# First feed-forward of a four-layer stack: integer codes through int8, a maximum from distances, and a new order of the steps around them

## The chip, the cores and the metric

One Trainium2 chip, one core. The metric is the device time of one launch in microseconds (us). The engines are named as the profile names them: PE (TensorE), with PEld for its weight loads; DVE (VectorE); ACT (ScalarE); POOL (GpSimd); SP (SyncE), which issues the DMAs.

## What is computed

Four layers, each with an attention over a context of 77 tokens and a feed-forward, on x of 8 batches x 128 tokens x 128 features. All weights and inputs stay in SBUF after the start. The change lies in the first feed-forward (and in what stands beside it in time: keys and values of the second attention, and the ternary weights of the second feed-forward). The first feed-forward, cut to what matters:

```python
def _layernorm(x): return (x - mean(x)) / sqrt(var(x) + 1e-5)     # over the 128 features
def act_fake_quant(x, clip_factor):
    scale = sigmoid(clip_factor) * max(abs(x)) / 127.0            # one maximum over the whole tensor
    return clip(round(x / scale), -128, 127) * scale
def weight_fake_quant(w):
    scale = max(abs(w), axis=1, keepdims=True) / 127.0
    return clip(round(w / scale), -128, 127) * scale
z = _layernorm(x)
h = silu(act_fake_quant(z) @ weight_fake_quant(w_gate).T) * (act_fake_quant(z) @ weight_fake_quant(w_up).T)
x = x + tanh(g_ffn[0]) * (act_fake_quant(h) @ weight_fake_quant(w_down).T)   # 128 -> 352 -> 128
```

The weights of the second feed-forward (512 wide) are `clip(round(w / mean(abs(w))), -1, 1)`.

## The kernel before

Everything is written by hand, one program per engine, with semaphores. The order in each program is the order of execution; there is no scheduler. Tiles have 128 partitions. The 8 batches are worked on in two halves of four (`half(t, g)`), so one half of an activation is 128x512. The hidden layer of 352 is cut into chunks of 128, 128 and 96 rows, so the first feed-forward has six products n = 0 to 5 (half g = n // 3, chunk c = n % 3), each written to two of the four banks of `SBK` (gate and up), used in turn.

Where two instructions on DVE depend on each other, `settle()` waits until the earlier one is done; `step()` counts it.

The first feed-forward on DVE (lines 1207 to 1299), in order:
1. The codes of the gate and up weights: absolute maxima, the inverse (line 1212), a product `WF0q` (line 1216), then rounding by adding and subtracting a large constant, `WF0c` in bf16 (line 1225). PE transposes them (line 1916), and ACT copies them to `WF0T` (line 813).
2. `normalise(1, 0)` writes half 0 of Z; `absmax` over it; the same for half 1 (lines 1221 to 1228); their maximum is `pm` (line 1230). PE spreads `pm` over all partitions (`global_max`, line 1899), and DVE reads it back into `gm` (line 1142). From it come the scale `qs` and its inverse `qi`.
3. PE transposes both halves of Z into the banks `OB`; ACT copies them to `ZT` (line 806). DVE then makes the codes of each half in three passes: times `qi` and at most 127 (line 1243), at least -128 and plus the large constant (line 1245), minus the constant into `ZCT` in bf16 (line 1247).
4. `rounded_wd0()` makes the codes `WD0c` of the down weights and a diagonal `diag` of their scales (lines 1185 to 1194).
5. For n = 0 to 5: PE multiplies (lines 1950, 1951), ACT applies Silu (line 832), DVE forms `H` (line 1257) and its absolute maximum `hm` (line 1260). Product n may start when `H` of n - 2 is there (line 1948), since the bank is then free.
6. The maximum of the six (line 1262) goes through PE again (`global_max(1)`). Meanwhile DVE clamps 1536 columns of the second feed-forward's weights, `WF1r` (line 1264), which ACT had scaled and shifted (lines 817, 842) and now turns to bf16 `WF1c` (line 849).
7. DVE makes the codes of H in two passes for each n (lines 1274, 1280), twelve instructions. ACT subtracts the constant into bf16 `HC` (line 857). PE multiplies by `WD0T` into `OB` (line 1976). DVE adds the result to X (lines 1293, 1296), takes the statistics of the next layernorm and normalises.

ACT, after the six `HC`: a load of the Exp table (line 859), keys `KT3` and values `V3` of the fourth attention (lines 862 to 865), `WF1T` (line 868). PE starts the second attention when `KT3`, `V3` and `WF1T` are there (lines 1998 to 2001), with five filling matmuls ahead of the transposes of Z. `keep_busy(n, bank)` (line 1796) issues n matmuls whose results nobody reads. The keys and values of the second attention (`keys(WK1)`, `values_of(WV1)`, lines 1906, 1925) are made on PE ahead of the six products; ACT evacuates them (lines 810, 822), POOL spreads the keys over the heads (`block_keys`, line 597), and SP places the values by 12 DMAs (line 532), then those of the fourth attention.

Of the kernel before, what the change touches and what calls it, by code (L numbers as in the profile page):

```python
# [15 lines left out]
BF16 = mybir.dt.bfloat16  # L16
ALU = mybir.AluOpType
# [3 lines left out]
P = 128  # L21
# [59 lines left out]
def z_count(l, g):  # L81

    return HB * (2 * sum(k not in PLAIN for k in range(l)) + g + 1)
# [14 lines left out]
def flamingo_stack(nc, x, ctx_in, g_xattn, g_ffn,  # L98
# [4 lines left out]
    with ExitStack() as ctx:  # L103
# [63 lines left out]
        WF0q = SG[:, 0:6 * P].rearrange("p (c d) -> p c d", c=6)  # L167
# [5 lines left out]
        WD0q = SG[:, 6 * P:6 * P + I0]  # L173
# [50 lines left out]
        WF1r = HQ  # L224
        WF1c = sb("WF1c", [P, 12, P], BF16)
# [116 lines left out]
        s_f0_q = signal("f0_q")  # L342
# [104 lines left out]
        s_wf1_round = signal("wf1_round")  # L447
# [5 lines left out]
        s_z_ready = signal("z_ready")  # L453
        s_zc_psum = signal("zc_psum")
# [96 lines left out]
        def _(eng):  # L551
# [23 lines left out]
            v.tensor_scalar(centre[:, :], ident[:, :], -1.0 / P, None, ALU.add).then_inc(s_centre, 1)  # L575
            v.memset(PN[:, :, S:S + 1], 1.0).then_inc(s_pn_ones, 1)
# [37 lines left out]
            eng.wait_ge(s_zct0, 2)  # L614
# [92 lines left out]
        def _(eng):  # L707
# [81 lines left out]
            absolute_sums(1)  # L789
            absolute_sums(2)  # L790
            for g, src in enumerate((TB[1], SBK[3])):
# [16 lines left out]
            for g in range(2):  # L808
                eng.wait_ge(s_kt_psum, g + 1)
                act(half(KT1, g), SBK[g][:, 0:HB * S].rearrange("p (b s) -> p b s", s=S),  # L810
                    ACT.Identity, bias=bk1[:, 0:1]).then_inc(s_kt, 1)
            eng.wait_ge(s_wf0_psum, 1)
            evac(WF0T[:, :, :], TBb[0][:, 0:6 * P].rearrange("p (c d) -> p c d", d=P), s_wf0t)
            z_transposed_for_codes(0, OB)
            eng.wait_ge(s_wf1_scale, 1)
            for k in range(2):
                act(WF1r[:, 512 * k:512 * (k + 1)], WF1[:, 4 * k:4 * k + 4, :].rearrange("p c d -> p (c d)"),
                    ACT.Copy, scale=wscale[:, k:k + 1], bias=ROUND).then_inc(s_wf1_sum, 1)
            eng.wait_ge(s_v_ones, 2)
            for g in range(2):  # L820
# [3 lines left out]
            act(bq1s[:, :], bq1[:, :], ACT.Copy, scale=float(H1.e) ** -0.5).then_inc(s_act_step, 1)  # L824

            for n in range(6):
                g, c = divmod(n, 3)
                r = I0C[c]
                if n == 0:
# [3 lines left out]
                    ACT.Silu, scale=gs0[0:r, c:c + 1]).then_inc(s_silu, 1)  # L833
                if n == 1:
                    eng.wait_ge(s_wf0_psum, 2)
                    evac(WD0T[:, 0:2, :], TBb[1][:, 0:2 * P].rearrange("p (c d) -> p c d", d=P), s_wf0t)
                    evac(WD0T[0:96, 2, :], TBb[1][0:96, 2 * P:3 * P], s_wf0t)
                if n == 2:
                    eng.wait_ge(s_wf0_psum, 3)
                    evac(wd0row[:, :], TB[1][:, 256:256 + P], s_wf0t)  # L840
                if n == 3:
                    act(WF1r[:, 1024:1536], WF1[:, 8:12, :].rearrange("p c d -> p (c d)"),
                        ACT.Copy, scale=wscale[:, 2:3], bias=ROUND).then_inc(s_wf1_sum, 1)
# [22 lines left out]
            for k in range(3):  # L866
                eng.wait_ge(s_wf1_psum, k + 1)
                evac(WF1T[:, 4 * k:4 * k + 4, :],
                     (TBb[0], TBb[1], SBK2b)[k][:, 0:HT].rearrange("p (b d) -> p b d", d=P), s_wf1t)
# [209 lines left out]
        def _(eng):  # L1079
# [105 lines left out]
            def rounded_wd0():  # L1185
                settle()
                step(ts(wd0s[:, :], wd0a[:, :], 1.0 / 127.0, None, ALU.mult))
                settle()
                ts(diag[:, :], ident[:, :], wd0s[:, 0:1], None, ALU.mult).then_inc(s_wf0_code, 1)
# [3 lines left out]
                settle()  # L1193
                ts(WD0c[:, 0:I0], WD0q[:, :], ROUND, ROUND, ALU.add, ALU.subtract).then_inc(s_wf0_code, 1)
# [1203 lines left out]
```

## Time and profile before

| | us |
|---|---|
| three runs | 257.56, 257.75, 254.0 |
| median | 257.56 |
| the profiled execution: its time | 254.18 |
| the profiled execution: its span | 252.0 |
| busy in the span: PE / DVE / ACT / POOL | 211.4 / 190.9 / 137.0 / 73.0 |
| mean granted clock of TensorE | 0.986 |

The span is what the trace covers; 2.2 us of the time lie around it. The profiled execution agrees with the shortest of the three runs; the other two are 3.4 to 3.6 us longer. PE's busy time contains all the filling matmuls, so its 84% says little. The first feed-forward with its surroundings takes the stretch from about 23 to 57 us of the span, and everything after it depends on it through X.

### The profile page before, as it was taken

How to read it: one execution, taken by the hardware profiler on the slowest of the kernel's cores; microseconds unless marked ns; L12 is line 12 of the kernel's file. 1: busy time of each engine (PE TensorE's matmuls, PEld its weight loads, DVE VectorE, ACT ScalarE, POOL GpSimd, SP SyncE). 2: the span in 40 equal slices, each digit the busy share in tenths (PEclk: the TensorE clock that was granted, in tenths of full speed). 3: DMA queues.
4: the chain of work that ended last, by engine and by line, in shares of the span. 5: the costliest groups of instructions: out<-in, count | busy, mean ns of one | idle time of the engine just before them, and what ended most of it. 6: DMA issues, size and time to landing. Idle time of an engine off the chain costs nothing. (4 is left out here: it accounts for less than half of the span.)

```text
span 252.0 us, 4050 instructions
## 1 busy us (share of the span) xinstructions
PE 211.4 (84%) x1433; PEld 149.3 (59%) x1436; DVE 190.9 (76%) x515; ACT 137.0 (54%) x252; POOL 73.0 (29%) x99
## 2 busy tenths in 40 slices
PE   6888858769799967879799788779999999986895
PEld 3664524444698833444489376656678778743375
DVE  3478989996956489997548979959979875566782
ACT  6658654863936655791343544453675676242740
POOL 5144050034399949004302610423020010041000
PEclk9999999999859999999999999999999999999999
DMA  5467122013221000000000000000000000000002
GB/s 159 114 172 181 49 28 27 3 7 18 16 13 9 3 0 0 0 3 0 1 3 0 1 3 0 0 0 3 0 1 3 0 0 3 0 3 0 0 0 83
DMA packets 25874, 5.69 MB, mean 23 GB/s; under 512 B 17806, under 2 KB 25599, under 8 KB 25855
## 3 DMA queue, kind: packets, MB, share of 16 engines
q1 hardware_dynamic: 25855, 5.45, 11.2%
q8 instruction: 11, 0.18, 0.3%
q14 instruction: 8, 0.07, 0.1%
HBM read 4.23 MB, written 0.52 MB: 19 GB/s over the span
## 5 line engine op out<-in xcount | busy, mean ns | idle before, releaser
L1799 PE MATMUL SB<-identb 128*128 128x512 bf16 x125 | 32.4, 379 | 3.1 <-ACT WF1T L711 2.2
L582 POOL TENSOR_SCALAR veps<-meanvar 128x4 f32<-128x4 f32 x12 | 3.9, 324 | 96.0 <-DVE meanvar L1109 96.0
L2060 PEld LDWEIGHTS OB<-VC,HQ 128*128 128x128 f32 x240 | 29.9, 203 | 2.0 <-ACT HQ L711 1.2
L2060 PE MATMUL OB<-VC,HQ 128*128 128x81 f32 (+2 forms) x240 | 30.7, 286 | 0.2
L711 ACT ACTIVATE HQ<-TB 128x512 f32<-128x512 f32 (+1 forms) x36 | 18.8, 526 | 20.6 <-PE TB L2034 20.0
L1337 DVE TENSOR_REDUCE mxu<-SB 128x8 f32<-128x616 f32 x24 | 18.0, 792 | 9.1 <-PE SB L2021 9.1
L1799 PEld LDWEIGHTS SB<-identb 128*128 128x128 bf16 x125 | 11.8, 99 | 12.9 <-issue 4.0
L2034 PE MATMUL TB<-ident,SP 128*128 128x128 f32 x120 | 18.3, 288 | 1.3
L1343 DVE TENSOR_TENSOR SP<-SB,mxu 128x616 f32<-128x616 f32 x24 | 18.0, 790 | 0.0
L1104 DVE TENSOR_REDUCE hm<-H 128x1 f32<-128x512 f32 (+1 forms) x22 | 15.1, 686 | 3.2 <-ACT H L1070 2.6
L2034 PEld LDWEIGHTS TB<-ident,SP 128*128 128x128 f32 x120 | 14.3, 149 | 4.1 <-issue 3.9
L1799 PE MATMUL TB<-identb 128*128 128x512 bf16 x56 | 14.0, 379 | 0.0
L584 POOL TENSOR_TENSOR rstd<-veps,minus_half 128x4 f32<-128x4 f32 x12 | 13.1, 1089 | 1.0
L908 ACT ACTIVATE SP<-SP,rstd 128x616 f32<-128x616 f32 x16 | 12.0, 799 | 0.4 <-DVE SP L1343 0.4
L711 ACT ACTIVATE ZT<-TB 128x512 f32<-128x512 f32 x7 | 4.2, 597 | 14.4 <-PE TB L1808 14.4
L1799 PE MATMUL OB<-identb 128*128 128x512 bf16 x32 | 10.2, 426 | 2.2 <-POOL identb L574 2.2
L600 POOL TENSOR_TENSOR KB<-A,hmask 128x154 f32<-128x154 f32 (+1 forms) x16 | 9.4, 622 | 7.4 <-DVE ZCT L1247 7.4
L2021 PE MATMUL SB<-KB,TMP 32*128 32x154 f32 (+1 forms) x128 | 9.7, 394 | 2.1 <-DVE SP L1343 1.6
L1124 DVE TENSOR_SCALAR Z<-X,meanvar,rstd 128x128 f32<-128x128 f32 x32 | 9.0, 343 | 2.1 <-POOL rstd L584 2.0
L1320 DVE RECIPROCAL rcu<-OB 128x16 f32<-128x16 f32 x12 | 3.0, 252 | 9.1 <-PE OB L2060 9.0
L1118 DVE BATCH_NORM_STATS2 stats<-X 128x6 f32<-128x128 f32 x40 | 8.7, 280 | 1.4 <-DMA X<-in_x 1.2
L1070 ACT ACTIVATE H<-SB,bin,gs 128x512 f32<-128x512 f32 x8 | 6.2, 777 | 5.6 <-PE SB L2350 5.1
(379 smaller groups left out, 514.6 us busy)
## 6 DMA issues: line engine op xcount, KB each, us to landing
X<-in_x SPq DMA_DIRECT2D x2, 256.0 KB, 3.8
C<-in_ctx SPq DMA_DIRECT2D x2, 154.0 KB
WF<-in_L_ffn_w_gate SPq DMA_DIRECT2D x2, 128.0 KB, 2.4
WF<-in_L_ffn_w_up SPq DMA_DIRECT2D x2, 128.0 KB, 2.4
WF<-in_L_ffn_w_gate SPq DMA_DIRECT2D x1, 256.0 KB, 3.0
WF<-in_L_ffn_w_up SPq DMA_DIRECT2D x1, 256.0 KB, 3.4
WF<-in_L_ffn_w_down SPq DMA_DIRECT2D x1, 256.0 KB, 4.0
WIN<-in_L_ffn_W_in SPq DMA_DIRECT2D x1, 256.0 KB
```

The lines of the kernel that those rows point to most:

```text
L584: v.tensor_tensor(rstd[:, b], veps[:, b], minus_half[:, b], ALU.pow).then_inc(s_rstd, 1)
L600: v.tensor_tensor(kb[:, b, :, :], kt[:, b, :].unsqueeze(1).to_broadcast([P, hd.per_quad, S]), mask[:, :].unsqueeze(2).to_broadcast([P, hd. ...
L711: act(dst, src, ACT.Copy).then_inc(name, 1)
L908: act(part, part, ACT.Exp, scale=rstd[:, k:k + 1]).then_inc(s_a_exp, 1)
L1104: return v.tensor_reduce(dst, src, axis, ALU.max, apply_absolute_value=True)
L1124: ts(Z[:, b, :], X[:, b, :], meanvar[:, b, 0:1], rstd[:, b:b + 1], ALU.subtract, ALU.mult).then_inc(s_z_ready, 1)
L1337: step(v.tensor_reduce(most(i), hd.piece_of_scores(SB4, i), AX.X, ALU.max))
L1343: tt(SP[:, u % 2, at:at + PIECE].rearrange("p (j h s) -> p j h s", j=rows, s=S), hd.piece_of_scores(SB4, i), most(i).unsqueeze(3).to_broad ...
L1799: mm(bank_[:, :], identb[:, :], identb[:, :].unsqueeze(1).to_broadcast([P, 4, P]), start=True, stop=True)
L2021: last = mm(SBK[j][:, i * hd.cols:(i + 1) * hd.cols], QT[q, b, :], kb[q, b, :, :].rearrange("p h s -> p (h s)"), start=True, stop=True)
L2034: last = tr(TB[(3 * n + t) % 2][:, (k - k0) * P:(k - k0 + 1) * P], SP[:, u % 2, k * P:(k + 1) * P], ident[:, :])
L2060: last = mm(copies_of(hd, i, at, k), PTT[:, u % 2, i * hd.ch + c, :], vc[:, u * hd.ub + i, c, 0:k].unsqueeze(1).to_broadcast([P, hd.copies ...
```

## The change

Six things are changed together.
- **Codes through int8.** The conversion to int8 on the write rounds and clamps. Where the kernel before used one or two passes with a large constant and a bf16 write, the new one writes int8 once (`WF0q`, `WD0q`, `ZI8`, `WF1q`, `HI8`) and copies to bf16 for PE. For H, DVE makes six int8 passes; ACT copies five of them to bf16, DVE the sixth.
- **Z codes from PSUM.** DVE scales the transposed Z straight from the bank `OB`; ACT's copy to `ZT` is gone from this stage.
- **Maximum from distances.** For half 1 of Z, ACT computes `TMP` = mean - x for each batch, and later `Z` = `TMP` times the token's factor `rstd` (so this half has the opposite sign, and is scaled by `qneg` = -`qi`). DVE takes the absolute maximum of `TMP` per token and batch, and multiplies these four columns by `rstd`.
- **Order on DVE.** `rounded_wd0` stands between the maximum and its return from PE; the copy of `WF0c` and the maximum of the down weights stand in an earlier place; `diag` is made on POOL.
- **Order on PE and ACT.** The keys and values of the second attention are made between the six products instead of ahead of them; ten of the filling matmuls of this stretch are gone (30 to 20); `transpose_wd0` goes from n = 1 to n = 5. On ACT the scaling of `WF1`, and the evacuations of those keys and values, stand between the Silus.
- **Order on ACT behind the codes.** `WF1T`, then `KT3` and `V3`, then the Exp table.

The core of the diff:

```diff
-        WF0q = SG[:, 0:6 * P].rearrange("p (c d) -> p c d", c=6)
+        WF0q = SG[:, 0:192].bitcast(I8).rearrange("p (c d) -> p c d", c=6)
+        HI8 = HQ[:, 0:1024].bitcast(I8)
 # POOL
-            eng.wait_ge(s_zct0, 2)
+            eng.wait_ge(s_wf0_code, 2)
+            v.tensor_tensor(diag[:, :], ident[:, :], wd0s[:, 0:1].to_broadcast([P, P]), ALU.mult).then_inc(s_diag, 1)
             block_keys(H1, KT1, KB1, hmask1, s_kb1, 2)
 # ACT
             absolute_sums(1)
+            for b in range(HB, B):
+                eng.wait_ge(s_ln_aggr, 2 * HB + b + 1)
+                act(TMP[:, b, :], X[:, b, :], ACT.Identity, scale=-1.0, bias=meanvar[:, b, 0:1]).then_inc(s_apart0, 1)
+            eng.wait_ge(s_apart0, HB)
+            eng.wait_ge(s_rstd, 4)
+            for b in range(HB, B):
+                act(Z[:, b, :], TMP[:, b, :], ACT.Copy, scale=rstd[:, b:b + 1]).then_inc(s_z1_ready, 1)
             absolute_sums(2)
...
-            z_transposed_for_codes(0, OB)
...
                 act(SG[0:r, n * HT:(n + 1) * HT], SBK[2 * (n % 2)][0:r, :],
                     ACT.Silu, scale=gs0[0:r, c:c + 1]).then_inc(s_silu, 1)
+                if n == 0:
+                    eng.wait_ge(s_code8, 2)
+                    evac(half(ZCT, 1), half(ZI8, 1), s_zct)
                 if n == 1:
+                    first_keys(0)
+                    first_keys(1)
                 if n == 2:
+                    rounded_wf1(0)
                 if n == 3:
+                    values1(0)
+                    values1(1)
+                if n == 4:
+                    rounded_wf1(1)
+            rounded_wf1(2)
...
-            for n in range(6):
+            for n in range(5):
                 r = I0C[n % 3]
-                eng.wait_ge(s_f0_q, n + 1)
-                act(HC[0:r, n * HT:(n + 1) * HT], HQ[0:r, n * HT:(n + 1) * HT],
-                    ACT.Copy, bias=-ROUND).then_inc(s_h_code, 1)
-            nc.scalar.preload_act_table(ACT.Exp)
+                eng.wait_ge(s_code8, 2 + n + 1)
+                evac(HC[0:r, n * HT:(n + 1) * HT], HI8[0:r, n * HT:(n + 1) * HT], s_h_code)
 # DVE
+            step(absmax(apart0[:, HB:HB + 1], half(Z, 0), AX.XY))
+            eng.wait_ge(s_apart0, HB)
+            step(absmax(apart0[:, 0:HB], half(TMP, 1)))
+            settle()
+            eng.wait_ge(s_rstd, 4)
+            step(tt(apart0[:, 0:HB], apart0[:, 0:HB], rstd[:, HB:B], ALU.mult))
+            settle()
+            v.tensor_reduce(pm[:, 0:1], apart0[:, :], AX.X, ALU.max).then_inc(s_g_pm, 1)
+            rounded_wd0()
+            global_max_everywhere(0)
...
+            ts(half(ZI8, 0), cols(OB[0]), qi[:, 0:1], None, ALU.mult).then_inc(s_code8, 1)
+            step(ts(qneg[:, 0:1], qi[:, 0:1], -1.0, None, ALU.mult))
+            eng.wait_ge(s_code8, 1)
+            v.tensor_copy(half(ZCT, 0), half(ZI8, 0)).then_inc(s_zct0, 1)
+            ts(gs0[:, :], wf0s[:, :], qs[:, 0:1], None, ALU.mult).then_inc(s_f0_gs, 1)
+            settle()
+            eng.wait_ge(s_zc_psum, 2)
+            ts(half(ZI8, 1), cols(OB[1]), qneg[:, 0:1], None, ALU.mult).then_inc(s_code8, 1)
             eng.wait_ge(s_wf1_mean, 1)
             step(ts(wmean[:, :], SBK[2][:, 0:3], 1.0 / (I1 * P), 1e-5, ALU.mult, ALU.max))
+            v.tensor_copy(WD0c[:, 0:I0], WD0q).then_inc(s_wf0_code, 1)
...
-            ts(WF1r[:, 0:1536], WF1r[:, 0:1536], ROUND + 1.0, ROUND - 1.0, ALU.min, ALU.max).then_inc(s_wf1_round, 1)
+            ts(WF1c[:, :, :].rearrange("p c d -> p (c d)"), WF1q, 1.0, -1.0, ALU.min, ALU.max).then_inc(s_wf1_code, 1)
...
+            for n in range(6):
                 r = I0C[n % 3]
-                return step(ts(SG[0:r, n * HT:(n + 1) * HT], H[0:r, n * HT:(n + 1) * HT], qi[:r, 1:2], 127.0,
-                               ALU.mult, ALU.min))
...
+                ts(HI8[0:r, n * HT:(n + 1) * HT], H[0:r, n * HT:(n + 1) * HT], qi[:r, 1:2], None,
+                   ALU.mult).then_inc(s_code8, 1)
+            eng.wait_ge(s_code8, 8)
+            v.tensor_copy(HC[0:r, 5 * HT:6 * HT], HI8[0:r, 5 * HT:6 * HT]).then_inc(s_h_code_last, 1)
 # PE
-            keys(WK1[:, :])
...
                 if n == 1:
-                    transpose_wd0()
-                elif n > 1:
-                    keep_busy(2, TB[0])
...
+                    eng.wait_ge(s_ld_a1, 128)
+                    first_keys(0)
+                    eng.wait_ge(s_cr, 2)
+                    eng.wait_ge(s_wf1_scale, 1)
+                if n == 2:
+                    first_keys(1)
+                if n == 3:
+                    eng.wait_ge(s_code8, 2)
+                    values_of(WV1[:, :], OB[0], 0)
+                    eng.wait_ge(s_zct, 1)
+                if n == 4:
+                    values_of(WV1[:, :], OB[1], 1)
+                if n == 5:
+                    transpose_wd0()
+                    keep_busy(1, TB[0])
```

## Rows read from the trace of the kernel before

**Rows 1.** The windows view: busy us (instructions) of each engine, granted TensorE clock, DMA share, GB/s

```profile
28.00:34.00 6.00, 3.58 (x28) 2.63 (x27) 5.62 (x19) 3.27 (x7) 1.78 (x4) 1.00 0.10 10
34.00:43.00 9.00, 7.39 (x39) 3.54 (x38) 8.27 (x14) 5.12 (x10) 1.66 (x5) 1.00 0.31 29
43.00:49.00 6.00, 4.68 (x44) 2.95 (x45) 5.89 (x18) 4.64 (x7) 0.00 (x0) 1.00 0.05 6
```

**Rows 2.** Timeline of DVE, 24 to 36 us: start, duration, engine, line, operation, tiles, idle before

```profile
24.65 0.69 DVE L1104 TENSOR_REDUCE pm<-Z 128x1 f32<-128x512 f32 x1
...
27.58 0.16 DVE L1230 TENSOR_TENSOR pm<-gm,pm 128x1 f32<-128x1 f32 x1
...
28.44 0.29 DVE L1142 TENSOR_REDUCE gm<-SB 128x1 f32<-128x128 f32 x1
...
29.22 0.49 DVE L1243 TENSOR_SCALAR TMP<-ZT,qi 128x512 f32<-128x512 f32 x1
...
32.18 0.56 DVE L1189 TENSOR_SCALAR diag<-ident,wd0s 128x128 f32<-128x128 f32 x1
...
33.68 0.74 DVE L1257 SCALAR_TENSOR_TENSOR H<-SB,gs,SG 128x512 f32<-128x512 f32 x1
...
35.62 0.75 DVE L1257 SCALAR_TENSOR_TENSOR H<-SB,gs,SG 128x512 f32<-128x512 f32 x1 [0.48 <-ACT SG L832]
```

**Rows 3.** Timeline of DVE, 42 to 61 us

```profile
42.63 0.16 DVE L1104 TENSOR_REDUCE pm<-hm 128x1 f32<-128x6 f32 x1
42.71 0.95 DVE L1264 TENSOR_SCALAR HQ<-HQ 128x1536 f32<-128x1536 f32 x1
...
44.45 0.88 DVE L1274 TENSOR_SCALAR SG<-H,qi 128x512 f32<-128x512 f32 x2
...
48.85 0.74 DVE L1293 SCALAR_TENSOR_TENSOR TMP<-OB,hscale,wd0row 128x512 f32<-128x512 f32 x1
...
53.11 1.12 DVE L1124 TENSOR_SCALAR Z<-X,meanvar,rstd 128x128 f32<-128x128 f32 x4
...
59.77 1.51 DVE L1337 TENSOR_REDUCE mxu<-SB 128x8 f32<-128x616 f32 x2 [1.69 <-PE SB L2021]
```

**Rows 4.** Groups by line and shape, DVE, whole span: busy us, mean ns of one

```profile
L1296 DVE TENSOR_TENSOR X<-TMP,X 128x512 f32<-128x512 f32 x2 | 1.4, 692 | 0.1
...
L1478 DVE TENSOR_SCALAR HC<-TB 128x512 bf16<-128x512 f32 x2 | 1.4, 682 | 0.0
...
L1247 DVE TENSOR_SCALAR ZCT<-ZQ 128x512 bf16<-128x512 f32 x2 | 0.9, 428 | 0.1
```

**Rows 5.** Timeline of ACT, 31 to 86 us

```profile
31.55 0.69 ACT L832 ACTIVATE SG<-SB,gs 128x512 f32<-128x512 f32 x1 [0.67 <-PE SB L1951]
...
43.69 1.48 ACT L849 ACTIVATE WF1c<-HQ 128x1536 bf16<-128x1536 f32 x1 [2.37 <-DVE HQ L1264]
...
49.79 1.28 ACT L859 ACT_TABLE_LOAD   x1
...
53.87 0.60 ACT L711 ACTIVATE WF1T<-SB 128x512 bf16<-128x512 bf16 x1
...
56.32 0.60 ACT L711 ACTIVATE ZT<-TB 128x512 f32<-128x512 f32 x1 [1.86 <-PE TB L1808]
...
85.05 1.26 ACT L875 ACTIVATE Z<-X,meanvar 128x128 f32<-128x128 f32 x4
```

**Rows 6.** Timeline of PE, 55 to 77 us

```profile
55.68 0.60 PE L1808 MATMUL TB<-ident,Z 128*128 128x128 f32 x4
...
67.51 4.53 PE L2060 MATMUL OB<-VC,HQ 128*128 128x102 f32 x20
...
75.22 1.04 PE L2060 MATMUL OB<-VC,HQ 128*128 128x102 f32 x8
```

**Rows 7.** The windows view again, inside the stretch with the lower clock

```profile
69.00:72.00 3.00, 3.00 (x16) 3.00 (x16) 2.47 (x4) 0.19 (x1) 2.65 (x2) 0.50 0.29 18
```

**Rows 8.** Timeline of SP's DMA queue, 30 to 33 us

```profile
30.86 3.18 SPq L532 DMA_DIRECT2D VC<-V  x3
```

More of the change, by code:

```diff
@@ L16 @@
 BF16 = mybir.dt.bfloat16
+I8 = mybir.dt.int8
 ALU = mybir.AluOpType
@@ L81, in z_count @@
 def z_count(l, g):
-    return HB * (2 * sum(k not in PLAIN for k in range(l)) + g + 1)
+    return HB * (2 * sum(k not in PLAIN for k in range(l)) + g + 1 - (l > 1))
 def placements(hd):
@@ L865, in _ @@
                  SBK[3][0:S, :].rearrange("p (k e) -> p k e", e=H3.e), s_v)
[L866 to L869, printed above, removed]
+            nc.scalar.preload_act_table(ACT.Exp)
+            act(bq1s[:, :], bq1[:, :], ACT.Copy, scale=float(H1.e) ** -0.5).then_inc(s_act_step, 1)
             def less_mean(l, g, batches=None):
@@ L1240, in _ @@
             settle()
-            for g in range(2):
-                eng.wait_ge(s_zt_codes, g + 1)
-                step(ts(half(TMP, g), half(ZT, g), qi[:, 0:1], 127.0, ALU.mult, ALU.min))
-                settle()
-                step(ts(half(ZQ, g), half(TMP, g), -128.0, ROUND, ALU.max, ALU.add))
-                settle()
-                ts(half(ZCT, g), half(ZQ, g), ROUND, None, ALU.subtract).then_inc(s_zct0, 1)
-                if g == 0:
-                    ts(gs0[:, :], wf0s[:, :], qs[:, 0:1], None, ALU.mult).then_inc(s_f0_gs, 1)
-            rounded_wd0()
+            eng.wait_ge(s_zc_psum, 1)
+            ts(half(ZI8, 0), cols(OB[0]), qi[:, 0:1], None, ALU.mult).then_inc(s_code8, 1)
[6 more added lines that the diff above has]
+            ts(half(ZI8, 1), cols(OB[1]), qneg[:, 0:1], None, ALU.mult).then_inc(s_code8, 1)
+            eng.wait_ge(s_wf1_mean, 1)
+            step(ts(wmean[:, :], SBK[2][:, 0:3], 1.0 / (I1 * P), 1e-5, ALU.mult, ALU.max))
+            v.tensor_copy(WD0c[:, 0:I0], WD0q).then_inc(s_wf0_code, 1)
+            settle()
+            v.reciprocal(wscale[:, :], wmean[:, :]).then_inc(s_wf1_scale, 1)
             for n in range(6):
@@ L1865, in _ @@
             values0(1)
-            eng.wait_ge(s_pn_ones, 1)
+            eng.wait_ge(s_consts, 3)
             eng.wait_ge(s_ld_b0, 32)
@@ L1917, in _, with first_keys @@
             last.then_inc(s_wf0_psum, 1)
-            transpose_z(1, 1, z_count(1, 1), sig=s_zc_psum, banks=OB)
-            eng.wait_ge(s_kt, 2)
+            eng.wait_ge(s_s_sub, 2)
+            eng.wait_ge(s_a0_relu, 2)
+            keep_busy(6, SBK[0])
+            transpose_z(1, 0, z_count(1, 0), sig=s_zc_psum, banks=OB)
             keep_busy(3, SBK[0])
+            for i, b in halves(1):
+                eng.wait_ge(s_z1_ready, i + 1)
+                last = tr(OB[1][:, i * P:(i + 1) * P], Z[:, b, :], ident[:, :])
+            last.then_inc(s_zc_psum, 1)
             global_max(0)
-            eng.wait_ge(s_cr, 2)
-            for g in range(2):
-                eng.wait_ge(s_zt_codes, g + 1)
-                values_of(WV1[:, :], OB[g], g)
+            eng.wait_ge(s_wf1_sum, 3)
+            mm(SBK[2][:, 0:3], ones[:, :], wsum[:, :], start=True, stop=True).then_inc(s_wf1_mean, 1)
+            def first_keys(g):
+                mm(TB[g][:, 0:HB * S], WK1[:, :], half(CT, g).rearrange("p b s -> p (b s)"),
+                   start=True, stop=True).then_inc(s_kt_psum, 1)
             def transpose_wd0():
                 eng.wait_ge(s_wf0_code, 3)
+                eng.wait_ge(s_kt, 2)
+                eng.wait_ge(s_diag, 1)
                 for c in range(3):
```

143 lines of the change are left out of this document (57 added, 86 removed).

## The prediction, written before the changed kernel was timed

> **What bounds the kernel now.** I read the page first (the shares by engine), then the windows of the stretch from 28 to 49 us, then the timeline of each engine there. The windows show DVE busy for 5.62 of 6.00, 8.27 of 9.00 and 5.89 of 6.00 us, and ACT for 3.27, 5.12 and 4.64 [rows 1]. PE's figures contain its filling matmuls. So DVE is the bound of the first feed-forward, and its timeline has one wait between its first product H and its last, 0.48 us for a Silu [rows 2]. What leaves DVE's list here leaves the time. The stretch ends otherwise: the Z of the second attention is ready when DVE's instruction of 53.11 ends, at 54.23 [rows 3], but PE transposes it only at 55.68 [rows 6], since it waits for ACT's last `WF1T`, which ends at 54.47 [rows 5], and then runs five filling matmuls. DVE's first instruction of the attention, at 59.77, had waited 1.69 us for PE [rows 3]. So behind the feed-forward ACT and PE bound it, and DVE's gain gets through only if ACT's list is shorter too.
>
> **The change part by part.** I follow the markers of DVE's timeline; "new" times are my forecast on the same clock.
>
> *The maximum.* Up to the first `absmax` of Z nothing on the path changes: the product `WF0q`, the copy of `WF0c` and the maximum of the down weights go into places where DVE waits for ACT. The first `absmax` ends at 25.34 and `pm` stood at 27.74 [rows 2]. In between lay the `WF0c` pass, half of `normalise` and the second `absmax`. Now: the second `absmax` (0.69, its first 0.08 under the end of the one before), then a product and a maximum of a few columns (0.16 each, by the row of `pm`): 26.3, or 1.4 us sooner. ACT has to have the four `TMP` by 25.3: four such activations take 1.26 us [rows 5] and can start at about 23.2, so they have it at 24.5. Their `Z` comes at about 26.1, in time for PE.
>
> *The scale.* `gm` was read at 28.44 and the first code pass began at 29.22, 0.78 later [rows 2]. Now `rounded_wd0` lies in front of `gm` (about 0.8 us, two small ones and one over 352 columns): `gm` at 27.2, first pass at 28.0. It covers the way of `pm` through PE, which costs nothing more. One collision: POOL makes `diag` just then. Before, the 128x128 `diag` pass on DVE took 0.56 us [rows 2], more than a 128x512 one (0.49 [rows 2]). I add 0.3 us: 28.3.
>
> The Trainium skill (SBUF — State Buffer, "Who interferes with whom") says that a DVE instruction in a two-port mode and a GpSimd one block each other for a whole instruction. The slow `diag` agrees, POOL having started on the keys then. By that rule the collision costs nothing or one instruction of POOL, and the sum is 0.3 us lower or stays.
>
> *The Z codes.* Three passes from 29.22, the third 0.43 [rows 4], gave the first `ZCT` at 30.63. Now one pass that reads PSUM; the nearest row is 0.68 [rows 4], against 0.43 from SBUF, and I take 0.68. Then the copy from int8. No row shows int8. The nearest row by size and place (a pass of 512 columns, SBUF to SBUF, with a conversion to bf16) is 0.43; the other bound is one element at a time, 0.69 as in a two-source instruction [rows 4]. I take 0.43, because the conversion to bf16 does not cost against the f32 pass. First `ZCT` at 29.4, 1.2 sooner. Then `gs0` (0.15), the second pass (0.68), `wmean` (0.15), the copy of `WD0c` (0.3) and `wscale` (0.2): DVE is free for H at 30.9, before 33.68 [rows 2]. The first Silu, before at 31.55 [rows 5], must end by then: `ZCT` 29.4, PE some 0.4, Silu 0.69 gives 30.5. It holds. Gain 2.8.
>
> *The six products.* From 33.68 to the small maximum at 42.63 [rows 2, 3] are 8.95 us, 0.48 of them waiting. Without the wait 8.5; I keep 0.2 of it, as ACT now has between the Silus one copy, two key evacuations, two value evacuations and two scalings of `WF1` (about 4 us at 0.5 to 0.6 each), with `WD0T`, `wd0row` and one scaling gone. Six Silus and these are about 7.5 of 8.5 us. Maximum at 39.6, gain 3.0. PE's key and value products take the place of filling matmuls.
>
> *The clamp.* 0.95 us for 1536 columns [rows 3], covering `global_max(1)`; the same instruction now reads int8 and writes bf16. Same price. ACT's 1.48 us for `WF1c`, which the first code pass over H had to wait behind [rows 5], is gone, but DVE did not stand still for it.
>
> *The H codes.* From 44.45 to 48.85 are twelve instructions in 4.40 us, 0.37 each [rows 3]. Now six passes of 0.38 and, after 0.05 of settling, one copy of 0.45: 2.8 us. Gain 1.6, in all 4.6: DVE reaches its addition to X at 44.2. PE is there, since ACT's five copies run one behind each pass at 0.5 to 0.6.
>
> *The junction.* Z of the second attention is ready 4.6 us sooner, at 49.6. ACT: last copy at about 44.6, three `WF1T` 1.6, two `KT3` 0.9, `V3` 0.6, so 47.7; PE's five filling matmuls end at 48.8. The table load (1.28, before ahead of them at 49.79 [rows 5]) is now behind `V3` and ends at 49.0, before ACT is wanted. So the wait of 1.45 us between Z (54.23) and its transposes (55.68 [rows 6]) goes as well: ACT's `ZT`, before at 56.32 [rows 5], comes 6.0 sooner. DVE arrives at the attention 4.6 sooner and had 1.69 to spare [rows 3], so 6.0 passes. POOL's factors `rstd` hang on DVE and move along.
>
> *SP.* The values `V1` come about 5 us later, when ACT has evacuated them near 36. SP issues their placements at 1.06 us each (3.18 for three [rows 8]), twelve are 12.7: by 49, and some us to land. Their first reader stood at 67.51 [rows 6] and comes at 61.5. Hidden by over 8 us. Those of `V3`, behind them in the queue, are for the fourth attention.
>
> **Sum.** 4.6 on DVE and 1.4 at the junction: 6.0 us. From the profiled execution (254.18, span 252.0) that is 248.2. The median of the runs shown is 3.4 higher; from it 251.5. Of four executions two lie near 254 and two near 257.6, so I put the forecast in the middle, 249.8.
>
> **Rivals.**
> 1. *int8 is slow on DVE*, one element at a time. About 1 ns for a column more than halves: clamp +0.8, the six passes +0.23 each (1.4), the last copy +0.25, `ZCT` +0.26, the two of the down weights +0.3: 3.0 us given back, 3.0 left. From the same middle 252.9. For: no row with int8, for conversions on ACT either. Against: the bf16 row costs no more than f32.
>
> The Trainium skill (VectorE: DVE Perf Modes, "What auto-detection actually checks") asks of the two-port mode only that one source and the destination lie in SBUF, and names no width. By that rule this rival falls, and the sum stays at 6.0.
>
> 2. *ACT and PE bound the six products.* Each Silu is late by 0.3 us, since a copy or a value product lies ahead of it: 5 x 0.3 = 1.5 on the path, 4.5 left, about 251.3. For: ACT has only 1 us to spare. Against: H of n - 2 leaves two steps of DVE for it.
> 3. *The gain is given back later.* Two things could: the junction keeps its 1.4 us, if `V3` is late by as much (251.2), or the granted clock. At 0.50 [rows 7], which is 1.2 GHz, twenty matmuls took 4.53 us; at full clock eight took 1.04, so twenty 2.6 [rows 6]. A stretch of about 6.6 us at half clock thus cost about 2.4 us with the transposes in it. One more such stretch: 252.2. It may also vanish: 247.4.
> 4. *Slower than before.* Place: 30 to 50 us, where ten filling matmuls are gone and PE waits between products. If the clock fell to 1.2 GHz there and stayed, at the 0.36 us per us of the rows above 20 us cost 7.2, more than the 6.0 gained: about 257.0 against a middle of 255.8. It decides from 17 us of low clock on. Against: before, PE stood still for over 2 us at 31 to 34, and the clock in that window was 1.00 [rows 1].
>
> The Trainium skill (TensorE: Matmul & The Clock Gate, Part 1) states that the throttled state is the default and activity releases it. It speaks against taking filling matmuls away; the row speaks for room.
>
> **How the numbers follow.** Chances: the forecast (5 to 7.5 us) 0.55, rival 1 0.12, rival 2 0.12, rival 3 0.17, rival 4 0.04. About 1% to 2% can be told from no change by a measurement of this kernel. A change of 2% is 5.1 us: the forecast and a part of rival 2 lie beyond it. Faster by over 2% 0.65, within 2% 0.31, slower 0.04. The range goes from 246.8 (a gain of 7.4 from the lower executions) to 253.8 (3.0 left, from the upper ones 254.6, cut to 8 in 10).
>
> **What would show it.** `pm` near 26.3; the first H near 30.9; the small maximum near 39.6; six int8 passes of about 0.4 us, not 0.7; the addition to X near 44.2; ACT's `ZT` of the second attention near 50.3, with PE's transposes waiting for DVE rather than for ACT. Wrong would be: int8 passes at 0.6 or more; DVE waiting for a Silu in each of the six; PE still waiting for `V3` or `WF1T` when Z is ready; a granted clock below 1 between 28 and 55 us.

## The result

| | us | executions |
|---|---|---|
| before | 257.65 median, 254.0 to 257.92 | 4 |
| changed | 248.23 median, 248.03 to 248.37 | 4 |
| ratio | 0.9716, 95% interval 0.9655 to 0.9776 | |
| span of the profiled execution | 252.0 before, 246.2 changed | |

The changed kernel is faster by 2.8%, inside the forecast range of 246.8 to 253.8, and 1.6 us below the forecast of 249.8. Profile against profile the gain is 254.18 - 248.03 = 6.15 us, against 6.0 in the sum; median against median it is 9.4 us. The second number hangs on which executions of the kernel before were caught. Its 34 executions beside the other kernels (here and in the experiments) lie at 253.6 to 254.3 (15 of them), at 254.8 to 255.6 (three), near 256.3 (eleven) and at 257.6 to 257.9 (five), and three of the four above are of the last kind. In the two later groups of runs that hold both kernels the medians differ by 8.2 and 6.6 us; the lowest times differ by 5.8 to 6.1 us in all three. The scatter has a cause of its own (below).

The windows view of the changed kernel, with the same columns and stretches as [rows 1]:

```profile
28.00:34.00 6.00, 4.84 (x27) 2.75 (x25) 5.53 (x14) 4.41 (x10) 1.06 (x3) 1.00 0.00 0
34.00:43.00 9.00, 6.95 (x55) 4.53 (x54) 8.72 (x19) 6.96 (x16) 2.19 (x6) 1.00 0.22 21
43.00:49.00 6.00, 5.27 (x43) 3.60 (x41) 5.54 (x17) 4.55 (x10) 1.27 (x2) 1.00 0.29 29
```

DVE is still the fullest. ACT has gone from 3.27 and 5.12 us to 4.41 and 6.96 in the first two stretches: what PE and ACT do for the second attention now lies under DVE's work. The DVE timeline of the changed kernel, for [rows 2] and [rows 3] (the work starts 0.33 us later on this trace's clock: the softmax maximum of half 1 stands at 13.91, before at 13.58):

```profile
26.52 0.16 DVE L1248 TENSOR_REDUCE pm<-apart 128x1 f32<-128x5 f32 x1
...
26.98 0.52 DVE L1209 TENSOR_SCALAR ZQ<-WD,wd0i 128x352 int8<-128x352 f32 x1
27.41 0.28 DVE L1161 TENSOR_REDUCE gm<-SB 128x1 f32<-128x128 f32 x1
...
28.17 0.75 DVE L1256 TENSOR_SCALAR ZQ<-OB,qi 128x512 int8<-128x512 f32 x1
...
28.96 0.43 DVE L1259 CAST ZCT<-ZQ 128x512 bf16<-128x512 int8 x1
...
30.94 0.75 DVE L1275 SCALAR_TENSOR_TENSOR H<-SB,gs,SG 128x512 f32<-128x512 f32 x1 [0.36 <-ACT SG L846]
...
39.33 0.16 DVE L1123 TENSOR_REDUCE pm<-hm 128x1 f32<-128x6 f32 x1
39.41 0.95 DVE L1282 TENSOR_SCALAR WF1c<-HQ 128x1536 bf16<-128x1536 int8 x1
...
41.15 2.46 DVE L1292 TENSOR_SCALAR HQ<-H,qi 128x512 int8<-128x512 f32 x6
43.65 0.42 DVE L1295 CAST HC<-HQ 96x512 bf16<-96x512 int8 x1
44.24 0.75 DVE L1299 SCALAR_TENSOR_TENSOR TMP<-OB,hscale,wd0row 128x512 f32<-128x512 f32 x1 [0.18 <-PE OB L1998]
...
53.97 1.51 DVE L1343 TENSOR_REDUCE mxu<-SB 128x8 f32<-128x616 f32 x2 [0.48 <-PE SB L2043]
```

Read as differences to [rows 2] and [rows 3]: `pm` is 1.06 us sooner, the first H 2.74, the small maximum 3.30, the addition to X 4.61, the first instruction of the second attention 5.80; counted from the softmax maximum of half 1, each is 0.33 more. The span is 5.8 shorter, so nothing is given back after 54 us. The int8 passes from SBUF cost what bf16 ones did: 0.43 us for a copy from int8, 2.46 for six passes into int8, 0.95 for the clamp of 1536 columns as before.

At the junction (the passage from the feed-forward to the second attention), ACT and PE of the changed kernel, for the rows of 49.79 and 53.87 in [rows 5] and of 55.68 in [rows 6]:

```profile
45.24 0.58 ACT L719 ACTIVATE WF1T<-SB 128x512 bf16<-128x512 bf16 x1
46.72 0.95 ACT L719 ACTIVATE A<-SB 128x308 f32<-128x308 f32 x2 [0.90 <-PE SB L1893]
48.11 0.59 ACT L719 ACTIVATE V<-SB 77x512 f32<-77x512 f32 x1 [0.45 <-PE SB L1898]
48.72 1.28 ACT L887 ACT_TABLE_LOAD   x1
...
50.52 0.60 ACT L719 ACTIVATE ZT<-TB 128x512 f32<-128x512 f32 x1 [0.30 <-PE TB L1814]
```

```profile
48.80 1.24 PE L1805 MATMUL SB<-identb 128*128 128x512 bf16 x5 [0.73 <-issue]
49.88 0.60 PE L1814 MATMUL TB<-ident,Z 128*128 128x128 f32 x4
```

`V3` ends at 48.70, the five filling matmuls run until 49.88, and Z was ready at 49.63 (its normalise starts at 48.52 and takes 1.11). So of the 1.45 us between Z and its transposes 0.25 are left.

### The profile page after: what moved, and what is told of

Same layout as the page of the kernel before. It is cut to its first block and busy times, and to the rows that moved or that the text cites. A ratio compares the mean times of both kernels' runs of the same rounds, so it can differ in the third digit from the quotient of the medians.

```text
span 246.2 us, 4033 instructions
## 1 busy us (share of the span) xinstructions
PE 209.8 (85%) x1426; PEld 148.8 (60%) x1426; DVE 187.0 (76%) x504; ACT 136.5 (55%) x257; POOL 73.0 (30%) x100
## 5 line engine op out<-in xcount | busy, mean ns | idle before, releaser
L1805 PE MATMUL SB<-identb 128*128 128x512 bf16 x131 | 33.8, 379 | 1.6 <-ACT H L1089 0.9
L1805 PEld LDWEIGHTS SB<-identb 128*128 128x128 bf16 x131 | 12.4, 99 | 11.9 <-issue 2.5
L1805 PE MATMUL TB<-identb 128*128 128x512 bf16 x40 | 9.8, 379 | 0.0
L1143 DVE TENSOR_SCALAR Z<-X,meanvar,rstd 128x128 f32<-128x128 f32 x28 | 7.8, 342 | 2.1 <-POOL rstd L591 2.0
```

The lines of the kernel that those rows point to most:

```text
L1805: mm(bank_[:, :], identb[:, :], identb[:, :].unsqueeze(1).to_broadcast([P, 4, P]), start=True, stop=True)
```

## The experiments

The runs come in three groups, each on one chip, with executions of the kernel before in between; the first group (the first four experiments) and the third (the last four rows) also hold the changed kernel unaltered, the second does not. For the stages I use one number, the distance from the start of the softmax maximum of half 1 (near 14 us, which no edit touches) to a later marker, because the start of the work moves by up to 1.2 us between executions. The distances are those of one profiled execution each, in us; the medians are of all executions. "Theory A" and the rivals B and C are those of the expectation printed in each place.

| kernel | time: median (lowest to highest), n | to `pm` | first H | small maximum | addition to X | second attention |
|---|---|---|---|---|---|---|
| before, first profile | 254.18 | 14.00 | 20.10 | 29.05 | 35.27 | 46.19 |
| changed, first profile | 248.03 | 12.61 | 17.03 | 25.42 | 30.33 | 40.06 |
| changed again | 248.09 (247.81 to 248.14), 4 | 12.60 | 17.01 | 25.40 | 30.32 | 40.04 |
| H codes in two passes | 248.94 (248.19 to 250.07), 4 | 12.60 | 17.01 | 25.40 | 31.61 | 41.19 |
| old order of ACT | 250.78 (250.46 to 251.01), 4 | 12.60 | 17.02 | 25.40 | 30.32 | 41.54 |
| no distances | 249.11 (249.01 to 249.35), 4 | 13.56 | 18.39 | 27.22 | 32.14 | 41.86 |
| before, junction order alone | 254.05 (252.36 to 255.14), 10 | 14.01 | 20.11 | 30.16 | 36.37 | 45.95 |
| more fill | 248.81 (248.41 to 249.12), 4 | 12.60 | 17.02 | 25.61 | 30.69 | 40.41 |
| no fill | 249.73 (248.94 to 250.0), 4 | 12.61 | 17.44 | 27.03 | 31.81 | 41.45 |
| down codes late | 248.93 (248.67 to 249.38), 4 | 12.61 | 17.49 | 25.87 | 30.78 | 40.50 |
| before, second profile | 257.6 | 14.01 | 20.10 | 29.72 | 35.93 | 48.33 |
| before, third profile | 255.27 | 14.00 | 20.10 | 29.72 | 35.94 | 46.86 |
| changed, beside the improved | 248.06 (247.79 to 248.38), 5 | 12.61 | 17.02 | 25.41 | 30.33 | 40.05 |
| improved | 247.55 (247.36 to 248.12), 6 | 12.60 | 16.91 | 25.29 | 29.95 | 39.53 |

**The changed kernel again**, no edit.

> The changed kernel unaltered, beside the kernel before on the same chip, as the mark for the other runs of this call. Theory A (the executions of the kernel before fall into two groups near 254 and 257.7 us, those of the changed kernel do not): all its times within 0.4 us of 248.2, while those of the kernel before scatter over 3.5 us. Rival B (both kernels scatter, and the four executions so far were luck): some of its times near 251.7.

Its ratio to the kernel before was 0.9713 (0.9654 to 0.9772). Its times stayed within 0.33 us, while seven executions of the kernel before in the same group lay at 253.93, 253.97, 256.21, 256.32, 256.34, 257.75 and 257.75. Theory A holds in that the changed kernel does not scatter; the kernel before has a third group, near 256.3, that it did not name.

**H codes in two passes.**

```diff
 # ACT
-            for n in range(5):
+            for n in range(6):
...
-                evac(HC[0:r, n * HT:(n + 1) * HT], HI8[0:r, n * HT:(n + 1) * HT], s_h_code)
...
+                act(HC[0:r, n * HT:(n + 1) * HT], HQ[0:r, n * HT:(n + 1) * HT],
+                    ACT.Copy, bias=-ROUND).then_inc(s_h_code, 1)
...
 # DVE
+                return step(ts(SG[0:r, n * HT:(n + 1) * HT], H[0:r, n * HT:(n + 1) * HT], qi[:r, 1:2], 127.0,
+                               ALU.mult, ALU.min))
...
+                ts(HQ[0:r, n * HT:(n + 1) * HT], SG[0:r, n * HT:(n + 1) * HT], -128.0, ROUND,
+                   ALU.max, ALU.add).then_inc(s_f0_q, 1)
...
-                ts(HI8[0:r, n * HT:(n + 1) * HT], H[0:r, n * HT:(n + 1) * HT], qi[:r, 1:2], None,
-                   ALU.mult).then_inc(s_code8, 1)
...
```

> The changed kernel with only the codes of H made as before: twelve f32 passes on DVE, six shifts to bf16 on ACT. Theory A (DVE is the bound here, 12 passes at 0.37 us against 6 at 0.41 and a copy of 0.42, plus 0.18 us of waiting that is there now): the addition to X comes at about 45.6 instead of 44.24, and 1.4 us are lost, 249.6 us. Rival B (ACT's list behind the codes is the bound, so its length decides): ACT gets its last code later too and has six instead of five, the second attention starts 1.8 us later, 250.0 us. Rival C (the gain of the H codes is hidden by the junction behind): under 0.5 us lost.

The addition to X came 1.29 us later and the second attention 1.14; the median is 0.85 us higher, with a scatter of 1.9 us. In the trace the twelve passes ran without a gap and the addition followed at once; ACT's `V3` was ready at 49.01, before PE had Z at 50.27. So DVE decided (theory A), not ACT. Rival C (the gain is hidden by the junction) is out. At the junction 0.15 of the 1.29 us came back, since PE's transposes came 0.06 us behind Z there, not 0.25.

**ACT's old order behind the codes.**

```diff
-            for k in range(3):
-                eng.wait_ge(s_wf1_psum, k + 1)
...
+            nc.scalar.preload_act_table(ACT.Exp)
             for g in range(2):
                 eng.wait_ge(s_kt_psum, g + 3)
...
-            nc.scalar.preload_act_table(ACT.Exp)
+            for k in range(3):
+                eng.wait_ge(s_wf1_psum, k + 1)
...
```

> The changed kernel with only ACT's order behind the codes as before: Exp table, keys and values of the fourth attention, then the three WF1T. Theory A (PE starts the second attention when the last of these is there, and the table load of 1.28 us then stands ahead of it): keys can be taken at 46.7, values at 48.1 to 48.7, then three copies of 0.52, so the last ends at about 50.3 instead of 48.7; PE's transposes of Z start at 51.4 instead of 49.9, 1.5 us lost, 249.7 us. Rival B (Z, ready at 49.6, is the bound and the order of ACT does not matter): no loss, 248.2 us.

Up to X nothing moved; the second attention came 1.48 us later, as theory A had it. The timeline of PE of this kernel shows the old wait back:

```profile
50.60 1.24 PE L1805 MATMUL SB<-identb 128*128 128x512 bf16 x5 [2.23 <-ACT WF1T L719]
51.68 0.60 PE L1814 MATMUL TB<-ident,Z 128*128 128x128 f32 x4
```

The time, though, rose by 2.7 us. The spans differ by 2.3 (248.6 against 246.3), and 1.15 of that is a later start of the work (14.23 against 13.08), which leaves 1.15 for the 1.48 of the junction. I can't say why all four times of this kernel are that high. The old wait of 2.23 us is there in full, and the clock behind it stayed at 1.00 in this execution.

**No distances.** The two ACT loops over `TMP` and `Z` are gone, and DVE has:

```diff
...
-            step(absmax(apart0[:, 0:HB], half(TMP, 1)))
...
+            for b in range(HB, B):
+                ts(Z[:, b, :], X[:, b, :], meanvar[:, b, 0:1], rstd[:, b:b + 1],
+                   ALU.subtract, ALU.mult).then_inc(s_z1_ready, 1)
+            eng.wait_ge(s_z1_ready, HB)
+            step(absmax(apart0[:, 0:1], half(Z, 1), AX.XY))
...
```

The second half of Z has its plus sign back.

> The changed kernel without the maximum from distances: DVE normalises the second half of Z as before and takes its maximum; the eight small ACT instructions are gone, the rest is as in the changed kernel (sign of the second half back to plus). Theory A (DVE is the bound, its list grows by a normalise of 1.0 us and shrinks by one small instruction of 0.16): the small maximum pm 0.8 to 1.0 us later, and as much in the time, 249.1 us. Rival B (ACT's eight instructions, 2.6 us, hold up what follows on ACT, so without them something is won back): under 0.4 us lost.

`pm` came 0.95 us later, as theory A had it. But the small maximum came 1.80 later: in this execution the granted clock was low from 30 to 34 us, and DVE waited 0.78 and 0.35 us for the first two Silus, where the changed kernel waited 0.36 and 0. So the median, 1.0 us above that of the changed kernel, agrees with the forecast of 249.1, but only the marker `pm` tells the price of the distances alone. The windows view, and from PE's timeline its wait for the Z codes:

```profile
26.00:30.00 4.00, 2.29 (x13) 1.14 (x11) 3.76 (x14) 0.00 (x0) 0.40 (x1) 1.00 0.21 62
30.00:34.00 4.00, 3.44 (x9) 2.15 (x11) 2.84 (x9) 2.09 (x4) 0.00 (x0) 0.57 0.00 0
```

```profile
30.56 0.63 PE L1963 MATMUL SB<-ZCT,WF0T 128*128 128x512 bf16 x1 [1.68 <-DVE ZCT L1253]
```

PE stood still for 1.68 us there, 1.08 in the changed kernel, and came back at 1.2 GHz. All 30 filling matmuls of this stretch and the keys and values among the products are in this kernel too.

**The junction order alone, in the kernel before.** The edit of the old order, the other way round.

> The kernel before with only the order of ACT behind the codes changed: WF1T first, then keys and values of the fourth attention, then the Exp table. Theory A (the wait of 1.45 us between Z at 54.23 and its transposes at 55.68 is ACT's doing): PE waits for the values instead, which end at about 53.1, so its five filling matmuls end at 54.2 and the transposes start with Z: 1.3 to 1.4 us won, against a like execution of the kernel before. Rival B (the table load now stands in the way of ACT's copy of Z, or of the keys): 0.3 us or less won.

From the addition to X to ACT's `ZT` the kernel before takes 7.47 us (48.85 to 56.32) and this one 6.12: 1.35 won, theory A. Yet the markers show only 0.24 at the second attention, since the profiled execution had lost 1.11 us before the small maximum, to low clock from 34 to 38 us. The times are less clear: the medians lie 0.25 us apart (254.05 against 254.30), the lowest 1.4 us (252.36 against 253.77), and the ratio is 0.9948 (0.9911 to 0.9985).

**More fill, no fill.** In the first, three filling matmuls ahead of product 4, two more ahead of product 5 and four more ahead of `global_max(1)`; in the second, all 30 filling matmuls (`keep_busy`) from the transposes of Z to the last H code product are taken out (20 of them up to `WF1T`'s transposes, 10 between the H code products).

> The changed kernel with eight more... nine more filling matmuls in the stretch from 34 to 40 us (three ahead of product 4, two ahead of product 5, four ahead of the maximum over H). Theory A (PE has room there, the filling matmuls that went were not needed for the clock and do not cost either): the time moves by under 0.3 us. Rival B (PE is near the bound, so each filling matmul of 0.22 us delays a product): up to 2 us lost. Rival C (the clock was held up by them later on): the stretch at half clock around 62 to 68 us gets shorter or goes, 1 to 2.4 us won.

> The changed kernel without any of the 30 filling matmuls that stand between the transposes of Z (22 us) and the last product with H codes (46 us). Theory A (the rival of the prediction that ended slower: PE idles more and the granted clock falls to 1.2 GHz somewhere between 25 and 50 us): the granted clock in the windows view is below 1 there, and the time grows by 1 to 5 us at about 0.36 us for each us of low clock. Rival B (the products, keys and values that now stand between are activity enough): the clock stays 1.00 and the time is within 0.3 us of the changed kernel.

More fill lost 0.35 us at the second attention: 0.19 in the products and 0.16 at the maximum, where PE came later; its median is 0.6 to 0.8 us above those of the changed kernel. So PE had less room than theory A said, but a product was not delayed by each filling matmul (rival B) either. Nothing came back for it (rival C): the clock was 1.00 from 23 to 60 us with and without, and the low stretches behind (62 to 66 and 86 to 90 us) lie as those of the changed kernel in the third group.

No fill lost 1.39 us there and 1.5 to 1.7 in the median. Its windows view:

```profile
20.00:26.00 6.00, 3.35 (x24) 1.87 (x23) 5.38 (x23) 4.86 (x13) 2.74 (x4) 1.00 0.73 200
26.00:28.00 2.00, 1.67 (x8) 1.09 (x7) 1.79 (x9) 2.00 (x6) 0.40 (x1) 0.83 0.16 45
28.00:34.00 6.00, 4.48 (x10) 2.41 (x11) 4.76 (x13) 3.37 (x7) 0.00 (x0) 0.50 0.00 0
34.00:43.00 9.00, 6.71 (x54) 5.05 (x52) 8.15 (x16) 7.00 (x14) 3.26 (x8) 0.99 0.16 16
44.00:48.00 4.00, 3.90 (x27) 2.98 (x28) 3.85 (x11) 3.43 (x7) 0.00 (x0) 0.57 0.32 32
```

and PE's timeline:

```profile
25.11 0.63 PE L1814 MATMUL OB<-ident,Z 128*128 128x128 f32 x4 [2.65 <-DVE Z L1143]
...
29.52 0.58 PE L1964 MATMUL SB<-ZCT,WF0T 128*128 128x512 bf16 x1 [1.86 <-DVE ZCT L1259]
```

PE had stood still for 2.65 us before the first transposes of Z and for 1.86 before product 0, and ran at 1.2 GHz from 27 to 34 us. Theory A holds: the mechanism of the prediction's slower rival exists. Its price here was 1.6 us up to the small maximum for some 7 us of low clock, 0.23 us for each, against the 0.36 of the prediction; the second low stretch, 44 to 48 us, shows no cost at the markers.

**Down codes late.**

```diff
-            rounded_wd0()
             global_max_everywhere(0)
...
+            settle()
+            v.reciprocal(wscale[:, :], wmean[:, :]).then_inc(s_wf1_scale, 1)
+            rounded_wd0()
+            settle()
             v.tensor_copy(WD0c[:, 0:I0], WD0q).then_inc(s_wf0_code, 1)
-            settle()
-            v.reciprocal(wscale[:, :], wmean[:, :]).then_inc(s_wf1_scale, 1)
```

> The changed kernel with only the codes of the down weights moved back behind the Z codes, as before. Theory A (in their new place they are covered by the way of the maximum through PE, in the old one they are on DVE's path): gm is read 0.1 to 0.2 us sooner, but the first H comes about 0.8 us later, less the 0.36 us that DVE waited for the first Silu, less 0.15: 0.3 to 0.5 us lost, 248.6 us. Rival B (the move is worth their whole 0.9 us): 0.8 us lost or more.

The first H came 0.46 us later, the second attention 0.44, and the median is 0.7 to 0.9 us higher. Theory A holds. DVE's timeline shows what filled the freed place:

```profile
26.62 0.29 DVE L1161 TENSOR_REDUCE gm<-SB 128x1 f32<-128x128 f32 x1 [0.58 <-PE SB L1908]
```

DVE waits 0.58 us for PE there, so the order is worth about half of the 0.9 us that it moves.

**Two more profiles of the kernel before.**

> The kernel before, unaltered, for a second profile of it. Its executions lie near 254.0, 256.3 and 257.7 us. Theory A (the difference between them is where the granted clock falls to 1.2 GHz in an execution): a profile of 256 us or more shows low stretches at other places or more of them than the one from 67.5 to 74.3 us in the profile of 254.18 us, and its markers fall behind just there. Rival B (something else, loads at the start for instance): the markers fall behind where the clock is full.

> The same once more, since one profile may fall on any of the three times. Theory A and rival B as for the other look at the kernel before.

The execution of 257.6 us, its windows view and PE's timeline at two places:

```profile
30.00:34.00 4.00, 2.11 (x14) 1.13 (x12) 3.76 (x12) 2.22 (x5) 1.13 (x3) 1.00 0.12 13
35.00:39.00 4.00, 4.00 (x13) 1.51 (x12) 3.15 (x6) 2.00 (x6) 1.32 (x4) 0.57 0.31 28
39.00:44.00 5.00, 4.24 (x23) 2.13 (x21) 4.64 (x8) 3.13 (x5) 0.00 (x0) 1.00 0.34 32
52.00:55.00 3.00, 1.71 (x12) 1.22 (x10) 2.81 (x12) 2.51 (x6) 1.27 (x2) 1.00 0.00 0
56.00:59.00 3.00, 3.00 (x10) 1.62 (x11) 2.70 (x10) 0.00 (x0) 1.64 (x3) 0.50 0.36 20
```

```profile
34.47 0.34 PE L1931 MATMUL TB<-identb,HC 128*128 128x128 bf16 x3 [2.36 <-DVE HC L1194]
...
36.20 0.63 PE L1950 MATMUL SB<-ZCT,WF0T 128*96 128x512 bf16 x1
...
40.50 0.42 PE L1950 MATMUL SB<-ZCT,WF0T 128*96 128x512 bf16 x1 [0.27 <-DVE H L1257]
...
55.93 2.29 PE L1799 MATMUL SB<-identb 128*128 128x512 bf16 x5 [2.23 <-ACT WF1T L711]
58.02 1.06 PE L1808 MATMUL TB<-ident,Z 128*128 128x128 f32 x4
```

PE stood still for 2.36 us while it waited for the codes of the down weights, and soon after the clock was 1.2 GHz: a product takes 0.63 us instead of 0.42, and the small maximum is 0.67 late. It stood still again for 2.23 us at the junction; the clock was low from 55 to 59, the five filling matmuls took 2.29 us instead of 1.24 and the four transposes 1.06 instead of 0.60. Up to the second attention this execution is 2.14 us behind the first profile. The execution of 255.27 us had low clock from 34 to 38 only in this stage, and is 0.67 behind; at the junction it waited the same 2.23 us, and the clock stayed at 1.00. Theory A holds for the part before 60 us: the markers fall behind where the clock is low. Of the 3.5 us between the spans of the slower execution and of the first profile, 0.65 are a later start, 2.14 these two places, and 0.7 lie behind the second attention, where the slower one had low stretches near 93 and 117 us and the first profile its one near 70.

**Improved.** Three edits.

```diff
+            eng.wait_ge(s_kt, 1)
             eng.wait_ge(s_wf0_code, 2)
...
-                    if g + c > 0:
+                    if g + c > 0 and (g, c) != (0, 2):
                         keep_busy(2, SBK[3])
...
-                    keep_busy(5, SBK[2])
+                    keep_busy(3, SBK[2])
```

> The changed kernel unaltered, as the mark for the improved one on the same chip: 248.1 us, within 0.3.

> The changed kernel with three small edits read from its trace: POOL makes diag only after the first keys (so it no longer collides with DVE's pass over the down weights, which took 0.52 us), no filling matmuls ahead of the third H code product (DVE waited 0.18 us for it), three instead of five filling matmuls where PE starts the second attention (Z was ready 0.25 us before they ended). Theory A (each of the three is on the path that sets the end): 0.15 + 0.18 + 0.25 = 0.58 us won, 247.5 us. Rival B (the filling matmuls taken out cost clock, or the steps are hidden): 248.1 us or more.

The second attention comes 0.52 us sooner: 0.12 are won up to the small maximum, 0.26 more up to the addition to X and 0.14 behind it. The medians differ by 0.51 us (ratio to the kernel before 0.9722, 0.9679 to 0.9764, against 0.9741 for the changed kernel beside it; one of its six times lies among the five beside it, and the others are lower than all five). Theory A holds; it had 0.58. DVE's timeline of the improved kernel:

```profile
26.24 0.40 DVE L1210 TENSOR_SCALAR ZQ<-WD,wd0i 128x352 int8<-128x352 f32 x1
...
42.80 0.42 DVE L1296 CAST HC<-HQ 96x512 bf16<-96x512 int8 x1
43.14 0.74 DVE L1300 SCALAR_TENSOR_TENSOR TMP<-OB,hscale,wd0row 128x512 f32<-128x512 f32 x1
```

The pass over the down weights takes 0.40 instead of 0.52, so POOL's `diag` had cost it 0.12 us; the wait of 0.18 before the addition to X is gone. The Trainium skill (SBUF — State Buffer, "Who interferes with whom") says that the two block each other for a whole instruction. The trace shows an interference, but less than that: `diag` ran from 26.89 to 27.29 us and the pass began at 26.98, so a whole block would have cost 0.31 us, and it cost 0.12.

## Why the prediction was right, and where it was off

- **What bounds it**: right. DVE bounds the products and codes (H codes in two passes lost 1.14 us although ACT was done in time), ACT and PE the junction (the order alone won 1.35 in the kernel before, and undoing it lost 1.48).
- **The maximum**: 1.4 us forecast, 1.39 from marker to marker (14.00 to 12.61); undone, 0.95 of it came back at `pm`. The rest fits the `WF0c` pass, 0.47 us of the old path, which now lies at 20.20; no run moved it back.
- **The down codes and the collision**: forecast 0.3 us of collision, measured 0.12. That they are covered by the maximum's way through PE: right by half, 0.46 us.
- **The Z codes**: the pass from PSUM was put at 0.68 and takes 0.75; the copy was put at 0.43 and takes it. First H 2.8 us sooner forecast, 3.07 measured from marker to marker: the collision was smaller than put, and the small instructions around the passes shorter. DVE was free earlier still and waited 0.36 us for the first Silu, which the prediction had ready before DVE.
- **The six products**: 8.7 us forecast from the first H to the small maximum, 8.39 measured (30.94 to 39.33), for the 0.2 us of waiting that I kept is not there. ACT, the second rival, did not hold DVE up between the first H and the last at full clock.
- **The H codes**: 2.8 us for seven instructions, 2.92 measured, and 0.18 of waiting that was not foreseen. X 4.6 us sooner forecast, 4.94 measured from marker to marker. Two misses cancel in part: up to the small maximum 3.63 us were won instead of 3.0, behind it 1.31 instead of 1.6.
- **The junction**: 1.4 us forecast, 1.2 measured. The step that was off is ACT's list: I let `KT3` follow `WF1T` at once, but PE had the keys ready only later, so ACT waited 0.90 and 0.45 us for PE, and `V3` ended at 48.70 (48.37 on the prediction's clock), not 47.7.
- **The gain given back later** (rival 3): out. 0.25 us of the 1.45 at the junction stayed, and the first profiles of both kernels have one low stretch of 7 us each (67 to 74 us before, 61 to 68 changed), so that it cancels between them.
- **int8 at one element at a time** (rival 1): out. 0.43 and 0.41 us for 512 columns. The Trainium skill (VectorE: DVE Perf Modes, "What auto-detection actually checks") names no width for the two-port mode (beside where the tensors lie, it asks for outer dimensions that are even or equal), and the trace agrees.
- **The placements on SP**: issued from 35.75 us, with their first reader at 61.71, which follows the work before it without a wait. Hidden.
- **The base of the sum**: the step that was off. I took the middle of two groups of times, 255.8, as if both kernels fell into them. From the profiled execution the sum gave 248.2, and the changed kernel has 247.8 to 248.4 in each of its thirteen executions. So the 1.6 us between forecast and result are this choice; the parts sum to 6.0, where 5.8 to 6.15 were measured. What I read as scatter of the measurement belongs to the kernel before. Four profiles have its wait of 2.4 us for the down codes, and in three of them the clock fell just behind it, for 0.67 to 1.11 us. Four have the wait of 2.2 us for `WF1T`, and in one of them the clock fell behind it, for 1.48 us. The change has neither wait. That a longer wait lets the clock fall is shown for the changed kernel (no fill). That these two waits make the scatter of the kernel before is an inference from where its clock fell: no run fills them and changes nothing else.
- **The slower rival's counterargument**: wrong. That PE stood still for over 2 us at clock 1.00 was true of one execution. In two of the three profiles of the kernel before, and in the one with the junction order alone, the clock fell just behind that wait. The rival itself exists as a mechanism (no fill: 1.2 GHz from 27 to 34 us), but it did not come about: in eight profiles (three of the changed kernel and those with H codes in two passes, old order, more fill, down codes late, improved) the clock was 1.00 from 23 to 60 us. The margin is small: without the distances it fell behind a wait of 1.68 us, with every filling matmul, key and value product in place. The Trainium skill (TensorE: Matmul & The Clock Gate, Part 1) has activity release the throttled clock, which agrees with what taking out the filling matmuls did. I had set it against the fills that go, and not against the waits that go with them.

What stays open: how much of the 3.3 us between the first medians' gain and the profiles' gain comes from these two places. The slowest profile shows 2.14 us up to 60 us; the low stretches behind 60 us occur in both kernels, at places that differ between executions (61 to 68 in one profile of the changed kernel, 83 to 90 with two more in another, the time being 248.0 and 248.1), and I did not separate them. Also open is the 2.7 us of the old order, of which 1.48 are explained. Of the 6.13 us won up to the second attention, runs that undo one part took back 0.95 (distances), 0.44 (down codes), 1.14 (H codes) and 1.48 (order on ACT), 4.0 together; no run undoes the Z codes, or the keys and values among the products, alone.

## What to carry to other kernels

Ask of every wait of TensorE what it costs when the clock falls behind it: a kernel whose own executions differ by 1% or 2% may be paying for that in some of them. Here the change has real work where the waits were, and its executions agree within 0.6 us; which of its parts did that was not taken apart. Filling matmuls are no free remedy: nine more cost 0.35 us. Before taking the middle of a scatter as a base, look at where the clock falls in more than one profile. And where one pass can convert and clamp on its write, count the passes on the full engine: six and a copy against twelve were worth 1.1 us here. The order of the copies on ACT and its table load was worth 1.4 to 1.5 us.

## What was not expected of the hardware

- The same program, unaltered, has its low-clock stretches in different places: 67 to 74 us; 35 to 38, 55 to 59, 93 to 100 and 117 to 120; 34 to 38, 68 to 72 and 92 to 96 in three profiles of the kernel before.
- A low stretch is cheaper where PE is not the bound (0.67 us for the one at 35 to 38, 1.11 for one at 34 to 38 in the kernel with the junction order alone) and dear where it is (1.48 us for the one at 55 to 59, between X and `ZT`).
- A wait of PE of the same length is followed by low clock in one execution and not in another: 2.2 us at the junction in one of four profiles, 2.4 us for the down codes in three of four.
- DVE's six int8 passes in a row took 0.41 us each, with the output a quarter as wide as in f32; a PSUM source with int8 output took 0.75 us, 0.07 more than the 0.68 of one with bf16 output [rows 4].
